# Side work spread over the heads and a re-ordered last attention phase in an AdaLN attention and mixture-of-experts kernel

### Which function is being tuned?

```python
# x: (4, 512, 512); 16 heads of 128; 16 indexer heads of 128; top-k 64; experts: 16, top 4, plus a shared one
mod = (silu(c) @ wmod).reshape(4, 6, 1, 512); sa, ca, ga, sb, cb, gb = ...
h = layernorm(x) * (1 + ca) + sa
# attention of one batch
qi, ki, iw = hadamard(h @ wq_idx), hadamard(h @ wk_idx), h @ w_iw
I = einsum('bth,bhts->bts', iw, relu(einsum('bthd,bsd->bhts', qi, ki)))   # causal
idx = top_k(I, 64)
q, k, v = h @ wq, h @ wk, h @ wv                     # one k and v for all heads
p = softmax(q . k[idx] * hd ** -0.5)
x = x + ga * ((p @ v[idx]) @ wo)
# experts
h = layernorm(x) * (1 + cb) + sb
out = sigmoid(h @ sgate) * (silu(h @ g) * (h @ u)) @ d + sum over the 4 chosen experts of coef_e * expert_e(h)
x = x + gb * out
```

### Which lines change?

The projections `v` and `iw` become one product of 144 columns, in banks PJ0 and PJ1. The layer norm of the next input, the gates and the splits of chunks 9 to 12 move to after or into other heads, the splits in halves on VectorE; chunks 11 and 12 are staged in `xr`. Phase 1 is written out on the engines that carry such work. In phases 1 to 3 each exponential's sum is inverted by itself, without ScalarE's copy. In the last phase a bank's scores wait for that bank's `top` of the head before, TensorE does `pv` before the next projection, VectorE does `q_lo` for the next head and the first two `p_lo` at the end of its own head, ScalarE does `o_hi` between the exponentials; at the end `pv` of head 14 stands behind the first output projections. TensorE's 36 looped steps are written out.

```diff
+        VI = HD + H
         def small(i, part, kt):
-            if i < 3:
+            if i < 2:
                 return wsm[:, part, (i * KT + kt) * HD:(i * KT + kt + 1) * HD]
-            a = 3 * KT * HD + kt * H
-            return wsm[:, part, a:a + H]
+            a = 2 * KT * HD + kt * VI
+            return wsm[:, part, a:a + VI]
...
-            return c % 4 if c < 9 else (1, 3)[(c - 9) % 2]
+            return c % 4 if c < 9 else (1, 3, 4, 4)[c - 9]
         def raw(c):
             n = SMALL if c == 0 else 2048
-            return stage[:, place(c), 0:n]
+            return xr[:].rearrange("p t d -> p (t d)") if place(c) == 4 else stage[:, place(c), 0:n]
...
-        def heads(eng, body, between=None, chunk=None):
-            body(0, 0)
-            if between:
-                between()
-            body(1, 1)
-            if chunk:
-                for h in range(1, 5):
-                    if h > 1:
-                        body(h, h % 2)
-                    chunk(h + 8)
-                body(5, 1)
-            with eng.Fori(6 if chunk else 2, H - 1, 2) as h:
-                body(h, 0)
-                body(h + 1, 1)
+        def heads(eng, body, after=None, ph=0):
+            plain = 2 if not after else H if ph == 1 else 6
+            for h in range(plain):
+                body(h, h % 2)
+                if after and h in after:
+                    after[h]()
+            if plain < H:
+                with eng.Fori(plain, H - 1, 2) as h:
+                    body(h, 0)
+                    body(h + 1, 1)
...
+                heads(sp, lambda h, u, b=b: turn(h, u, b),
+                      {2: store_gates, 4: reuse_xr, 10: lambda: load_chunk(12), 13: first_residual} if b == 0 else None, b + 1)
...
+                        pool.tensor_scalar(pn_of(u, last)[:, HI, span(t)], probs[:, span(t)], (erecS if last else erec)[:, i:i + 1],
+                                           1.0 if last else SP_, ALU.mult, ALU.mult).then_inc(s["pn_hi"], 1)
...
+                within = {3: lambda ph=ph: ln_sd(ph + 1)}
+                if ph == 1:
+                    within.update({h: (lambda c=c: split_hi(c)) for h, c in ((5, 9), (7, 10), (9, 11), (12, 12))})
+                def body(h, u, bi=bi, bs=bs, o_hi=o_hi, q_hi=q_hi, exps=exps, within=within):
                     gi, gs = H * bi + h, H * bs + h
                     act.wait_ge(s["qi_mm"], gi + 1)
                     act.activation(qiT[:, HI, :], PJ[0][:], ACT.Copy, scale=SQ / (SX * SW)).then_inc(s["qi_hi"], 1)
+                    if isinstance(h, int) and h in within:
+                        within[h]()
...
                 def last_body(h, u, bs=bs, o_hi=o_hi, q_hi=q_hi, exps=exps):
@@ -563,18 +592,15 @@
                     if isinstance(h, int) and h == 0:
                         q_hi(0, 0)
                         q_hi(1, 1)
-                    exps(h)
+                    exps(h, rows=(0, 1))
+                    if late(h):
+                        o_hi(h - 2, gs - 2)
+                    exps(h, rows=(2, 3))
                     if not (isinstance(h, int) and h >= H - 2):
                         q_hi(h + 2, u)
-                    if late(h):
-                        o_hi(h - 2, gs - 2)
-                def between(ph=ph):
-                    ln_sd(ph + 1)
...
+            def split_lo(c, half=None):
                 dve.wait_ge(s["w_hi"], c + 1)
-                dve.scalar_tensor_tensor(out=split_dst(c, LO), in0=raw(c), scalar=SW, in1=split_dst(c, HI),
-                                         op0=ALU.mult, op1=ALU.subtract).then_inc(s["w_lo"], 1)
+                n = slice(None) if half is None else slice(half * 1024, (half + 1) * 1024)
+                ins = dve.scalar_tensor_tensor(out=split_dst(c, LO)[:, n], in0=raw(c)[:, n], scalar=SW, in1=split_dst(c, HI)[:, n],
+                                               op0=ALU.mult, op1=ALU.subtract)
+                if half != 0:
+                    ins.then_inc(s["w_lo"], 1)
...
-                def rec(gs, n):
-                    dve.wait_ge(s["sum_ok"], 2 * gs + n + 1)
+                def rec(gs, i):
+                    dve.wait_ge(s["exp_ok"], 4 * gs + i + 1)
+                    dve.reciprocal(erec[:, i:i + 1], esum[:, i:i + 1]).then_inc(s["rec_ok"], 1)
+                def rec_pair(gs, n):
+                    dve.wait_ge(s["sum_ok"], 2 * (gs - H * (B - 1)) + n + 1)
...
                     gs = H * bs + h
                     for i in range(TT):
                         top(gs, i)
-                    rec(gs, 0)
-                    rec(gs, 1)
+                        if i >= 2:
+                            rec(gs, i - 2)
+                    rec(gs, 2)
+                    rec(gs, 3)
+                    dve.wait_ge(s["rec_ok"], 4 * gs + 4)
+                    dve.sem_inc(s["seen"])
+                    dve.tensor_scalar(erecS[:], erec[:], SP_, None, ALU.mult).then_inc(s["recs_ok"], 1)
...
-                def last_body(h, u, bs=bs, p_lo=p_lo, o_lo=o_lo, q_lo=q_lo, top=top, rec=rec):
+                def last_body(h, u, bs=bs, p_lo=p_lo, o_lo=o_lo, q_lo=q_lo, top=top, rec_pair=rec_pair):
                     gs = H * bs + h
                     prev = not (isinstance(h, int) and h == 0)
                     if not prev:
                         q_lo(0, 0)
-                        q_lo(1, 1)
-                    else:
-                        p_lo(gs - 1, 1 - u, (0, 1))
                     top(gs, 0)
                     if prev:
                         p_lo(gs - 1, 1 - u, (2,))
@@ -830,25 +868,27 @@
                     if prev:
                         p_lo(gs - 1, 1 - u, (3,))
                     top(gs, 2)
-                    rec(gs, 0)
                     top(gs, 3)
-                    if not (isinstance(h, int) and h >= H - 2):
-                        q_lo(h + 2, u)
+                    rec_pair(gs, 0)
+                    if not (isinstance(h, int) and h == H - 1):
+                        q_lo(h + 1, 1 - u)
                     if late(h):
                         o_lo(h - 2, gs - 2)
-                    rec(gs, 1)
+                    rec_pair(gs, 1)
+                    p_lo(gs, u, (0, 1))
+                after = {0: lambda ph=ph: ln_norm(ph + 1, (0, 1), ()), 1: lambda ph=ph: ln_norm(ph + 1, (2, 3), ()),
+                         3: lambda ph=ph: ln_norm(ph + 1, (), (0, 1)), 4: lambda ph=ph: ln_norm(ph + 1, (), (2, 3))}
+                if ph == 1:
+                    after[2] = gates
+                    after.update({h: (lambda c=c, half=half: split_lo(c, half)) for h, c, half in
+                                  ((5, 9, 0), (6, 9, 1), (7, 10, 0), (8, 10, 1), (9, 11, 0), (10, 11, 1), (12, 12, 0), (13, 12, 1))})
                 if do_idx:
-                    def between(ph=ph):
-                        ln_norm(ph + 1)
-                        if ph == 1:
-                            gates()
-                    heads(dve, body, between, split_lo if ph == 1 else None)
+                    heads(dve, body, after, ph)
...
-                for i, bank, n in ((2, VB, HD), (3, IB, H)):
-                    for t in range(TT):
-                        ins = three(bank[:, t * n:(t + 1) * n],
-                                    [((lambda a, t=t, k=k: hh[:, a, k, tok(t)]), (lambda c, i=i, k=k: small(i, c, k)))
-                                     for k in range(KT)])
-                    ins.then_inc(s["kv_mm"], 1)
+                for t in range(TT):
+                    ins = three(PJ[t // 2][:, t % 2 * VI:(t % 2 + 1) * VI],
+                                [((lambda a, t=t, k=k: hh[:, a, k, tok(t)]), (lambda c, k=k: small(2, c, k))) for k in range(KT)])
+                ins.then_inc(s["kv_mm"], 1)
...
-                    W(pe, s["sm_ok"], 4 * (H * bs + h))
+                    if bs < B - 1:
+                        W(pe, s["sm_ok"], 4 * (H * bs + h))
                     for i, t in enumerate(ROWS):
+                        if bs == B - 1 and i != 2:
+                            pe.wait_ge(s["sm_ok"], 4 * (H * bs + h - 1) + (1, 3, 3, 4)[i])
                         three(SB[i], [((lambda a: q[:, a, tok(t)]), (lambda c: kT[:, bs % 2, c, 0:(t + 1) * P]))]
                               ).then_inc(s["score_mm"], 1)
...
                     scores(h, QB[u][1])
-                    if not (isinstance(h, int) and h >= H - 2):
-                        q_project(h + 2, u)
                     if late(h):
                         for t in reversed(range(TT)):
                             pv(t, gs - 2, u)
+                    if not (isinstance(h, int) and h >= H - 2):
+                        q_project(h + 2, u)
...
-                first_half(range(TT - 1))
+                if do_idx:
+                    first_half(range(TT - 1))
+                else:
+                    first_half(range(TT - 2))
+                    for t in reversed(range(TT)):
+                        pv(t, g - 1, 0)
+                    first_half((TT - 2,))
```

(127 more changed lines are left out.)

19 lines of the change are left out of this document (5 added, 14 removed).

### What does the profiler show before the change?

One profiled execution on the slowest core, in us unless ns is written; L12 is line 12 of the kernel. 1 busy time (PEld: TensorE's weight loads), 2 busy tenths in 40 slices (PEclk: granted clock), 3 DMA queues, 4 the chain that ended last, 5 costly groups with the idle time before them and its releaser, 6 DMA issues. The chain is left out here.

```text
span 1951.7 us, 41739 instructions
## 1 busy us (share of the span) xinstructions
PE 1839.8 (94%) x13749; PEld 1153.7 (59%) x13749; DVE 1349.6 (69%) x2904; ACT 911.4 (47%) x1879; POOL 446.5 (23%) x581
## 2 busy tenths in 40 slices
PE   8898899999999999988897999999999999999995
PEld 6454465555664555545454434688878878874442
DVE  4788777877768777877636454576667666667786
ACT  4634555245541555345323323465656656553331
POOL 0000122012110122023201740142233322415530
PEclk8999999999999999999997999999999999999998
DMA  9184533033321433244412953587778777847755
GB/s 359 47 328 147 116 68 63 18 99 66 67 54 62 73 59 65 49 99 90 76 51 82 316 204 116 199 274 253 256 247 284 253 247 259 280 149 248 255 187 183
DMA packets 258307, 309.73 MB, mean 159 GB/s; under 512 B 177288, under 2 KB 178824, under 8 KB 252048
## 3 DMA queue, kind: packets, MB, share of 16 engines
q1 hardware_dynamic: 236432, 185.47, 33.7%
q0 software_dynamic: 21760, 122.70, 17.9%
HBM read 199.04 MB, written 67.13 MB: 136 GB/s over the span
## 5 line engine op out<-in xcount | busy, mean ns | idle before, releaser
L1899 PE MATMUL fb<-tiles,wp 128*128 128x256 f16 (+3 forms) x3456 | 331.3, 255 | 1.8 <-DVE tiles L1683 1.8
L1899 PEld LDWEIGHTS fb<-tiles,wp 128*128 128x128 f16 (+1 forms) x3456 | 299.6, 106 | 26.6 <-DVE wp L1627 1.9
L429 POOL TENSOR_SCALAR pn<-probs,erecS 128x512 f16<-128x512 f32 x224 | 121.9, 557 | 779.5 <-DVE erecS L784 775.0
L1840 PE MATMUL fb<-wide,wp 128*128 128x512 f16 x1056 | 236.7, 381 | 2.2 <-DVE wp L1627 2.2
L1627 DVE SCALAR_TENSOR_TENSOR wp<-raw,wp 128x1024 f16<-128x1024 f32 (+1 forms) x84 | 177.9, 2118 | 45.4 <-ACT wp L1413 45.4
L544 ACT ACTIVATE probs<-probs,nmx 128x512 f32<-128x512 f32 (+3 forms) x256 | 141.2, 552 | 124.0 <-DVE nmx L792 121.7
L877 PE MATMUL PJ<-hT,wide 128*128 128x512 f16 x768 | 181.9, 381 | 0.0
L1840 PEld LDWEIGHTS fb<-wide,wp 128*128 128x128 f16 x1056 | 103.8, 98 | 128.7 <-issue 3.5
L877 PE MATMUL PJ<-hT,wq 128*128 128x512 f16 x768 | 176.0, 379 | 1.6 <-ACT rl L465 1.6
L1913 PE MATMUL fb<-wp,rhp 128*128 128x512 f16 (+3 forms) x864 | 165.6, 346 | 2.6 <-DVE wp L1632 2.6
L498 ACT ACTIVATE rl<-LG 128x128 f32<-128x128 f32 (+3 forms) x256 | 102.5, 437 | 116.5 <-DVE idx L721 75.7
(11 more groups left out here) (251 smaller groups left out, 2860.1 us busy)
## 6 DMA issues: line engine op xcount, KB each, us to landing
raw<-in_w13s SPq DMA_DIRECT2D x44, 512.0 KB, 4.5
sorted_scratch<-xr SPq DMA_DIRECT2D x20, 1024.0 KB, 13.3
tiles<-sorted_scratch SPq DMA_DIRECT2D x32, 512.0 KB, 4.0
expert_scratch<-yb SPq DMA_DIRECT2D x32, 512.0 KB, 3.5
raw<-in_w2s SPq DMA_DIRECT2D x44, 256.0 KB, 2.8
wo<-in_wmod SPq DMA_DIRECT2D x6, 1024.0 KB, 13.7
xt<-in_x SPq DMA_DIRECT2D x20, 256.0 KB, 4.2
oT<-in_wqi SPq DMA_DIRECT2D x4, 1024.0 KB, 10.2
```

The lines of the kernel that those rows point to most:

```text
L429: pool.tensor_scalar(pn_of(u, b == B - 1)[:, HI, span(t)], probs[:, span(t)], erecS[:, i:i + 1], 1.0, ALU.mult, ALU.mult).then_inc(s["pn_h ...
L1840: ins = pe.matmul(bank[slot][:], wp13[:, wslot_, a, a0:a0 + P], hT[:, c, k, blk(b)], start=(i == 0), stop=(i == 11))
L1899: ins = pe.matmul(HB[ct][0:m, g, 0:w], wp13[:, slot, a, a0:a0 + m], xT[:, u, c * KT + kt, 0:w], start=(kt == 0 and p == 0), stop=(kt == KT ...
```

### How long did it take before?

| what | value |
|---|---|
| time, median of 3 runs (lowest to highest) | 1954.28 us (1953.04 to 1955.48) |
| profiled execution: time, span | 1953.38 us, 1951.7 us |
| busy share of the span: TensorE, VectorE, ScalarE, GpSimd | 94%, 69%, 47%, 23% |
| idle of TensorE, 200 to 300 us | 9.1 us |
| idle of TensorE, 300 to 800 us | 4.8 us |
| idle of TensorE, 800 to 960 us | 25.3 us |
| VectorE busy, 900 to 960 us | 45.0 of 60 us |
| TensorE, 192 matmuls of 16 columns for `iw`, busy | 5.4 us |
| TensorE, 192 matmuls of 128 columns for `v`, busy | 11.4 us |
| TensorE, two step bodies of the expert loop at a turn of the loop | 0.05 and 0.17 us longer than one inside |

### What happened to the run time?

Change in run time: -1.7%.

The changed kernel takes 1918.64 us (median of 4 runs, 1915.82 to 1920.92) beside 1953.66 us (4 runs): a ratio of 0.9825, with a 95% interval of 0.9811 to 0.9839. That is 35 us, or 1.75%, faster. The span of the profiled execution falls from 1951.7 to 1917.1 us.

The account below looks back on a forecast made before the run. TensorE was taken to bound the kernel, so gains come from filling its waits or dropping its matmuls: 12 + 1.5 + 11 + 6 + 4 + 0.5 = 35 us, less 2 us for new small waits, gives 33 us: 1921 us, between 1910 and 1937.

Parts of the forecast that it names:

- Last phase: Heads of the last attention phase: without VectorE's wait for ScalarE's query part, its work fits under TensorE, 11 us saved.
- The end of the phase: End of the last attention phase: output matmuls mostly cover DMA waits and later matmuls run at speed, 6 us saved.
- Phase 1: Phase 1: halved, later splits give back 11 us of TensorE's waits, and faster matmuls behind them 1 us.
- 2 us had been taken off in all: Whole kernel: new small waits were expected to cost 2 us of the summed gain.
- Phases 2 and 3: Phases 2 and 3: spreading the layer norm gives only 1 to 2 us, counted as 1.5 us.
- The joined projection: Joined projection of `v` and `iw`: saves about three quarters of 5.4 us, counted as 4 us.
- The written-out routed steps: TensorE's 36 steps: writing them out saves under 1 us, counted as 0.5 us, as loop turns cost 0.2 us.
- the rival: TensorE's 36 written-out steps: instruction fetches stall it about 1 us each, ending at 1957 us; any slower result given 0.05.

### Why was the prediction right?

The prediction was 1921 us, with a range of 1910 to 1937, and 1918.6 was measured. The mechanism of the last phase was named rightly, but that the sum came out within 3 us is in part luck: the gain of phase 1 was foreseen 5 us too large, that of the last phase 4 us too small, and 3.3 us come from scatter in the profiled executions.

**Main cause.** 20 of the 35 us come from the new order of the last attention phase: 15.1 us in its heads and 5.0 us at its end. In the kernel before, VectorE and ScalarE formed a closed chain in each head: the last minimum on VectorE let ScalarE do its last exponential and its sums, and only behind them did ScalarE make the high part of the next query, for which VectorE waited 1.46 us with the rest of its list behind it. Timeline of the kernel before, VectorE's last minimum of a head to that wait:

```profile
933.18 0.42 DVE L792 CUSTOM_DVE_ANT_0 probs<-PT,mask 128x256 f32<-128x256 f32 x1
...
933.66 0.50 ACT L544 ACTIVATE probs<-probs,nmx 128x256 f32<-128x256 f32 x1
...
934.28 0.20 ACT L548 ACTIVATE esumS<-esum 128x2 f32<-128x2 f32 x1
934.44 0.60 ACT L539 ACTIVATE qiT<-PJ 128x512 f16<-128x512 f32 x1
...
935.07 0.69 DVE L779 SCALAR_TENSOR_TENSOR qiT<-PJ,qiT 128x512 f16<-128x512 f32 x1 [1.46 <-ACT qiT L539]
```

The same place after, with the query taken one head later, so that its high part is long there:

```profile
884.29 0.41 DVE L828 CUSTOM_DVE_ANT_0 probs<-PT,mask 128x256 f32<-128x256 f32 x1
...
884.50 0.60 ACT L551 ACTIVATE oT<-OB 128x512 f32 x1 [0.24 <-PE OB L1027]
...
884.71 0.67 DVE L811 SCALAR_TENSOR_TENSOR qT<-PJ,qT 128x512 f16<-128x512 f32 x1
...
885.37 0.69 DVE L803 SCALAR_TENSOR_TENSOR oT<-OB,oT 128x512 f32 x1
```

VectorE's busy time a head is the same, 5.36 us before (42.86 in 8 heads) and 5.38 after (43.01 in 8); what went is the waiting between. With the whole last phase put back alone the kernel took 1942.6 us, 24 us more than the changed kernel, or 21.5 us by the ratios to the kernel before.

**The waits bank by bank are not the cause.** Though the change lets a bank's scores start when that bank is free, one wait for all minima with the new orders left 1920.3 us and 5.89 us a head, and the bank waits alone on the kernel before left 1953.5 us (ratio 1.0002) and 7.0 us a head. In the old order VectorE comes to the scores no sooner. In the new one the scores stand behind the low part of their query, which VectorE makes after its last minimum.

**Term by term.**

- Last phase, foreseen 11 us, measured 15.1 (108.2 to 93.1 us from its first projection to the scores of head 15). The mechanism was named rightly, VectorE's wait for ScalarE's query part; TensorE's own need was put at 6.1 us a head and is 5.89, and the gain was counted over 12 heads where 13 have it: from the scores of head 2 to those of head 15 it takes 75.9 us after and 90.7 before. Moving ScalarE's output part alone back behind the exponentials took 6.7 us of this stretch away again, so the query's new place on VectorE does not bring all of it by itself. How much that place, TensorE's order and the early low parts of the weights each bring, no run shows.
- The end of the phase, foreseen 6 us by covering the transpose with output matmuls, measured 5.0. With the old tail put back alone TensorE waited 4.0 us again, the matmuls behind it ran slower, and the stretch grew by 6.4 us, 5.1 of them in the changed part.
- Phase 1, foreseen 12 us, measured 7.0 (1.1 us ahead of it not counted), the largest miss. The waits were all put down to the split chunks; four of the five, 12.4 of the 14.4 us, stood behind chunks, and the first, 2.0 us in head 1, behind the layer norm and the gates. The split chunks did stop costing 3 us each. The step that failed is the silent one that all moved work finds slack: the gates, 4.5 us of VectorE, had stood under TensorE's filler matmuls of head 1 and were moved to head 2, where nothing covers them. With them back in front of the filler the wait of 3.7 us vanished and the kernel took 1912.5 us, better than the change itself. Halved splits also cost about 0.3 us at each of their heads, and the small waits of the phase come to 4.1 us, where 2 us had been taken off in all. The filler itself stayed, with little left to cover. VectorE's timeline in head 1 of the changed kernel, where the filler runs from 170.39 to 177.10 us:

```profile
169.48 0.66 DVE L847 SCALAR_TENSOR_TENSOR qiT<-PJ,qiT 128x512 f16<-128x512 f32 x1
...
177.62 0.92 DVE L751 SCALAR_TENSOR_TENSOR idx<-rl,iw,idx 128x128 f32<-128x128 f32 x2 [5.03 <-ACT rl L518]
```

The low part of the query that TensorE needs next is made before the filler starts, and VectorE then waits 5.0 us. No run left the filler out, so what its 6.7 us cost, or what they save by keeping TensorE busy, is not shown.

- Phases 2 and 3, foreseen 1.5 us for the spread layer norm: they are 1.2 and 1.4 us shorter (221.5 to 220.3 and 221.7 to 220.4), but 0.9 of each is the joined projection's, so the rest gave 0.8 us in both together. In each phase TensorE's waits of 0.9 and 0.4 us in head 1 go, three of about 0.5 us come, and the heads behind them gain some 0.4 us bit by bit, for which no run gives the cause.
- The joined projection, foreseen 4 us, measured 3.5: the 96 matmuls before take 3.90 us to the next product and the 48 after take 3.02, four times in the kernel, the first two of them ahead of phase 1. The Trainium skill, in TensorE: Matmul & The Clock Gate, section "Wait — 56ns, not 53.3ns?", states that matmuls start no closer than about 25 ns however few columns they have; 48 of 16 columns then cost 1.2 us, less 0.3 for 48 times 16 added columns, an estimate of 0.9 us that this trace agrees with.

```profile
123.06 3.17 PE L917 MATMUL PJ<-wsm,hT 128*128 128x144 f16 x48 [0.69 <-ACT rl L518]
126.08 5.34 PE L917 MATMUL LG<-hT,wsm 128*128 128x512 f16 x24
```

- The written-out routed steps, foreseen to save 0.5 us, and the rival by which TensorE would stall on fetching their instructions and the kernel end at 1957 us: from the first routed product to the shared expert it takes 511.5 us looped and 511.3 written out. The rival did not come about. The kernel before with bank waits, also looped, took 510.1, but there the last 18 matmuls took 4.06 us and not 5.75 (last section). Counted without that difference, the six written-out stretches agree within 0.1 us and the two looped ones are 0.2 and 0.6 us longer, about the 0.5 us foreseen.
- Not foreseen: 3.3 us between the router and the first routed product, which the change does not touch. In eight profiled executions of the kernels of this study that stretch took 215.6 to 221.9 us, without order by kernel, so it is scatter.

### What carries over to other kernels?

Where in-order engines feed each other in a loop, add up one engine's list for a turn and look for a wait inside it: the engine that is 75% busy can be the bound, and moving the waiting instruction one turn later can pay where a finer wait gives nothing, as here. Changes of order on several engines work as a set, and each has to be tested for whether the next wait takes its place. When side work is moved, look first at what covered it: work that cost nothing under filler matmuls becomes a wait elsewhere, here 3.7 us, and the filler stays behind.

### What did the runs show of the hardware?

The same wait of 3.7 us does not always cost the same. Windows of the changed kernel and of the same kernel with one wait for all minima in the last phase, which have the same code there (stretch in us, its length, busy us of TensorE, weight loads, VectorE, ScalarE and GpSimd with the number of instructions, granted clock, DMA share, GB/s):

```profile
200.00:214.00 14.00, 13.39 (x84) 8.19 (x85) 10.25 (x30) 7.14 (x18) 2.05 (x4) 0.79 0.19 36
```

```profile
200.00:214.00 14.00, 13.19 (x113) 8.37 (x114) 12.72 (x36) 7.90 (x20) 2.05 (x4) 1.00 0.26 50
```

In the first, TensorE's clock was granted at its lower level, 1.2 GHz, for part of the stretch behind the wait, a mean of 0.79, and the first six matmuls of the logits took 1.14 us instead of 0.67; in the second it stayed at 2.4 GHz, a mean of 1.00. From the filler to the next transposes the two took 164.3 and 162.1 us. So this wait may or may not cost another 2 us.

The end of the routed steps shows the same in all eight kernels. Each time TensorE waits 2.57 us for VectorE there. The 18 matmuls behind it took 5.75 us in six of the executions, with a granted clock of 0.69 over them in the kernel before and in the changed one, and 4.06 us in the other two, with 1.00. That is 1.7 us; six of the eight kernels have the same code there, and one of these is among the fast two.

The Trainium skill, in TensorE: Matmul & The Clock Gate, section "What's actually happening", says that the clock has two states, half and full; that agrees with the matmuls behind the 4.0 us wait that came back with the old end of the last phase: 3.36 us where 1.84 are needed, part of them at half rate.

The stretch ahead of the first projection of phase 1 ended between 147.1 and 156.2 us in the eight profiled executions, also in kernels with the same code there, and that alone is more than several of the effects in this study. By the filler of head 1 the marks lay between 168.9 and 174.6 us. Effects of a few us can therefore be told only stretch by stretch.
